# Two attention layers with feed-forward tails: the order of the half quads in layer A, and a tail table of its own for layer B

## The diff under test

In layer A a half quad issues the first transposed score, the two row scores, and the second transposed score, where it issued both transposed scores first. Layer B keeps its order, but within the row scores of both layers the upper half of the rows (r = 1) now comes before the lower. Jobs 10 to 14, which carry the tails of layer B, get a table of their own: the norm's transpose moves from (7, 1) to (9, 0), gates and ups from quads 8 to 13 to quads 10 to 15, and the down projection to quads 1 to 3 of the job after that (jobs 11 to 15), with its residual and the store of the output.

```diff
+TAIL_B = {(5, 1): "out_proj", (9, 0): "norm_mid", (10, 1): "gate0", (11, 1): "up0", (12, 1): "gate1",
+          (13, 1): "up1", (14, 1): "gate2", (15, 1): "up2"}
+LATE_B = {(1, 1): "late_part0", (2, 1): "late_part1", (3, 1): "late_down"}
...
+        self.late = self.job0 > NB + 2
...
-            steps.update(TAIL)
+            steps.update(TAIL if self.job0 < NB + 2 else TAIL_B)
+        if self.late:
+            steps.update(LATE_B)
...
-LOOP_B = (2, 7)
+LOOP_B = (3, 7)
...
+                    if g == 1 and turn.late:
+                        store_out(turn.tail_b - 1, turn.number("late_down"))
-                if turn.tail and turn.tail_layer == LB and turn.job0 < JOBS - 1:
+                if turn.job0 == NB + 1:
                     store_out(turn.tail_b, turn.number("down"))
...
-                for r in range(2):
+                for r in (1, 0):
                     part = slice(SIDE * r, SIDE * r + PROD)
                     mm = nc.tensor.matmul(bank[:, r, 0:keys], qr[part, g, pair, 128 * qt:128 * qt + 128],
...
+            def half_quad(turn, g, kb, pair):
+                unit = J * (QUADS * turn.job + TT * g + kb) + PAIRS * pair
+                group = turn.group_after(g, 2)
+                scores_t(turn.layer, g, kb, PAIRS * pair, unit)
+                if turn.layer == LB:
+                    scores_t(turn.layer, g, kb, PAIRS * pair + 1, unit + 1)
+                if group:
+                    scores(group[0], group[2], kb, pair, G * turn.job + g + 2, turn.job + (g >= 2))
+                if turn.layer == LA:
+                    scores_t(turn.layer, g, kb, PAIRS * pair + 1, unit + 1)
...
-                    scores_t(turn.layer, g, kb, 0, J * quad)
-                    scores_t(turn.layer, g, kb, 1, J * quad + 1)
-                    if group:
-                        scores(group[0], group[2], kb, 0, ahead, turn.job + (g >= 2))
+                    half_quad(turn, g, kb, 0)
...
+                    elif name == "late_down":
+                        residual(turn.tail_b - 1, number)
```

More of the change, by code:

```diff
@@ L62 @@
         (11, 1): "up1", (12, 1): "gate2", (13, 1): "up2", (14, 1): "part0", (15, 0): "part1", (15, 1): "down"}
-PIECES = {"part0": (0, 1), "part1": (1, 2), "down": (2, TT)}
+TAIL_B = {(5, 1): "out_proj", (9, 0): "norm_mid", (10, 1): "gate0", (11, 1): "up0", (12, 1): "gate1",
+          (13, 1): "up1", (14, 1): "gate2", (15, 1): "up2"}
+LATE_B = {(1, 1): "late_part0", (2, 1): "late_part1", (3, 1): "late_down"}
+PIECES = {"part0": (0, 1), "part1": (1, 2), "down": (2, TT),
+          "late_part0": (0, 1), "late_part1": (1, 2), "late_down": (2, TT)}
 TAIL_IN_LAST = {(5, 1): "out_proj", (7, 1): "norm_mid", (8, 1): "gate0", (9, 1): "up0", (11, 1): "gate1",
@@ L96, in __init__ @@
         self.steps = steps
-        whole = [name for _, name in sorted(steps.items()) if not name.startswith("part")]
+        whole = [name for _, name in sorted(steps.items()) if "part" not in name]
         self.order = {name: i for i, name in enumerate(whole)}
@@ L486, in step @@
                     return
-                number = turn.number("down" if name in PIECES else name)
+                number = turn.number("late_down" if name in LATE_B.values() else "down" if name in PIECES else name)
                 if name == "norm_A":
@@ L508, in step @@
                 elif name in PIECES:
-                    down_proj(number, *(PIECES[name] if turn.job0 < JOBS - 1 else ()))
+                    in_pieces = turn.job0 < JOBS - 1 or name in LATE_B.values()
+                    down_proj(number, *(PIECES[name] if in_pieces else ()))
                 elif name.startswith("gate"):
@@ L575, in body @@
                     quad = QUADS * turn.job + u
-                    group = turn.group_after(g, 2)
                     if kb == 0:
                         pe.wait_ge(shift_loaded, 16 * SHIFT_DMAS * (G * turn.job + g + 1))
-                    ahead = G * turn.job + g + 2
-                    scores_t(turn.layer, g, kb, 0, J * quad)
-                    scores_t(turn.layer, g, kb, 1, J * quad + 1)
-                    if group:
-                        scores(group[0], group[2], kb, 0, ahead, turn.job + (g >= 2))
+                    half_quad(turn, g, kb, 0)
                     if turn.job0 or u:
@@ L589, in body @@
                     step(turn, u, 0)
[L590 to L593, removed]
+                    half_quad(turn, g, kb, 1)
                     step(turn, u, 1)
@@ L694, in step @@
                 name = turn.steps.get((u, half))
-                if name is not None and not name.startswith("part"):
+                if name is not None and "part" not in name:
                     number = turn.number(name)
```

## What the kernel has to compute

```python
x = x + attn_a(layernorm(x))     # softmax(q k^T) v, no scale, then w2 and b2
x = x + ffn(layernorm(x))
x = x + attn_b(layernorm(x))     # rope on q and k, scale 1/sqrt(8), causal mask
x = x + ffn(layernorm(x))
# ffn(x) = (silu(x @ wg.T) * (x @ wu.T)) @ wd.T, hidden 384, weights int * 1/127
```

## The kernel as it stood

| | |
|---|---|
| time, median of 3 runs | 978.26 us (976.59 to 978.4) |
| the profiled execution | 976.05 us, span 974.3 us |
| PE (matmul) busy | 855.1 us, 88% |
| DVE busy | 669.6 us, 69% |
| ACT busy | 601.6 us, 62% |
| POOL busy | 276.8 us, 28% |
| granted TensorE clock, mean | 0.94 |
| chain that ended last | PE 65%, issue 15%, ACT 5%, DVE 4% |

### Profiler output for the unedited kernel

One profiled execution on the slowest core, in us unless ns is written; L12 is line 12 of the kernel. 1 busy time (PEld: TensorE's weight loads), 2 busy tenths in 40 slices (PEclk: granted clock), 3 DMA queues, 4 the chain that ended last, 5 costly groups with the idle time before them and its releaser, 6 DMA issues.

```text
span 974.3 us, 21872 instructions
## 1 busy us (share of the span) xinstructions
PE 855.1 (88%) x7232; PEld 349.9 (36%) x7232; DVE 669.6 (69%) x1024; ACT 601.6 (62%) x1290; POOL 276.8 (28%) x371
## 2 busy tenths in 40 slices
PE   2697899999999999899898979979899998989875
PEld 1221122323233332222244444434445354545333
DVE  4687788888887897878866656646666566656413
ACT  1167777777777777777786745635555555655540
POOL 3321231544436345252442525220201111020200
PEclk9579999999999999999999989969989898989897
DMA  5914141235444244424215141421202121112000
GB/s 137 216 37 105 42 99 40 70 70 114 96 93 112 48 97 98 89 51 95 59 29 113 41 109 31 113 53 25 77 24 62 37 62 39 46 39 51 20 20 22
DMA packets 66582, 67.72 MB, mean 70 GB/s; under 512 B 17376, under 2 KB 49120, under 8 KB 66528
## 3 DMA queue, kind: packets, MB, share of 16 engines
q1 hardware_dynamic: 66528, 67.02, 28.8%
HBM read 33.69 MB, written 27.79 MB: 63 GB/s over the span
## 4 chain that ended last, share of the span: by engine, by line
PE 65%; issue 15%; ACT 5%; SPq 5%; DVE 4%; POOL 2%; DMA 2%; POOLq 0%; ACTq 0%; DVEq 0%
PE ps_o L568 18%; PE ps_t L549 14%; PE ps_step L470 9%; PE ps_s L530 6%; PE ps_step L477 4%; PE ps_step L442 3%; ACT probs L690 3%; DVE shift_words L837 2%; PE ps_step L437 2%; PE ps_s L536 2%; PE ps_step L448 2%; PE ps_t L554 2%; SPq L336 1%; SPq L353 1%; SPq L374 1%
## 5 line engine op out<-in xcount | busy, mean ns | idle before, releaser
L837 DVE TENSOR_REDUCE shift_words<-ps_s 128x2 f32<-128x1024 f32 (+3 forms) x512 | 516.1, 1021 | 170.1 <-PE ps_s L536 111.8
L690 ACT ACTIVATE probs<-ps_t 128x512 f32<-128x512 f32 (+3 forms) x1024 | 485.1, 520 | 198.3 <-PE ps_t L554 111.7
L549 PE MATMUL ps_t<-qr,kr 51*128 51x512 bf16 (+3 forms) x1024 | 238.5, 358 | 50.0 <-ACT probs L690 39.3
L568 PE MATMUL ps_o<-probs,vaug 128*32 128x512 f32 (+3 forms) x2048 | 239.6, 541 | 0.5 <-ACT probs L690 0.5
L530 PE MATMUL ps_s<-kr,qr 48*128 48x512 bf16 (+3 forms) x1024 | 215.3, 355 | 12.9 <-DVE shift_words L837 10.6
L549 PEld LDWEIGHTS ps_t<-qr,kr 51*128 51x128 bf16 x1024 | 67.2, 93 | 310.8 <-ACT probs L690 253.2
L1006 POOL TENSOR_TENSOR shift_words<-shift_words 128x16 f32<-128x16 f32 x64 | 13.8, 215 | 298.2 <-DVE shift_words L837 298.2
L554 PE MATMUL ps_t<-halves_b 64*128 64x128 bf16 (+1 forms) x1024 | 86.3, 209 | 0.0
L536 PE MATMUL ps_s<-halves_b 64*128 64x128 bf16 (+1 forms) x1024 | 80.3, 207 | 0.0
L554 PEld LDWEIGHTS ps_t<-halves_b 64*128 64x128 bf16 x1024 | 65.9, 99 | 17.6 <-issue 5.8
L536 PEld LDWEIGHTS ps_s<-halves_b 64*128 64x128 bf16 x1024 | 61.8, 98 | 15.4 <-issue 4.0
(11 more groups left out here) (107 smaller groups left out, 685.1 us busy)
## 6 DMA issues: line engine op xcount, KB each, us to landing
parts_a<-qk_parts_A SPq DMA_DIRECT2D x56, 128.0 KB, 2.5
parts_b<-qk_parts_B SPq DMA_DIRECT2D x56, 128.0 KB, 2.5
qr<-parts_a SPq DMA_DIRECT2D x64, 96.0 KB, 2.6
kr<-parts_a SPq DMA_DIRECT2D x64, 96.0 KB, 2.7
qr<-parts_b SPq DMA_DIRECT2D x64, 96.0 KB, 2.5
kr<-parts_b SPq DMA_DIRECT2D x64, 96.0 KB, 2.5
o_cols<-o_raw SPq DMA_DIRECT2D x256, 16.0 KB
recip_cols<-recip SPq DMA_DIRECT2D x16, 256.0 KB, 3.6
```

Source lines behind the costliest of these rows:

```text
L549: mm = nc.tensor.matmul(bank[:, q0:T], kr[part, g, pair, 128 * kb:128 * kb + 128], qr[part, g, pair, q0:T], start=True, stop=layer == LA)
L568: mm = nc.tensor.matmul(ps_o[OROW * n:OROW * n + OROW, q0:T], vaug[:, g, kb, n, :], probs[:, kb % 2, j, q0:T], start=kb == 0, stop=kb == T ...
L690: nc.scalar.activation(probs[:, kb % 2, j, q0:T], ps_t[j % 2][:, q0:T], ACT.Exp, scale=1.0 if layer == LA else float(DH) ** -0.5).then_inc ...
L837: nc.vector.tensor_reduce(shift_words[:, g % 2, first:first + stride + 1:stride], ps_s[pair][:, :, 0:keys], AX.X, ALU.max, negate=True).th ...
```

## Forecast, written ahead of the run

TensorE was taken to set the pace in both layers, other engines mattering only where it waits for them. Gains 11.8 + 13 + 7 less 4 made 28 us, from 978.3 to 950 us, range 936 to 964.

## Timing with the edit

New time over old: 0.966, so faster.

The changed kernel took 944.15 us (median of 4 runs, 943.09 to 945.45), against 978.09 us before: a ratio of 0.966 (95% interval 0.9645 to 0.9674), about 33 us faster. The forecast was 950 us.

A forecast was written before the change was run, and what follows sets the result against it.

The forecast's parts named there:

- The wait: Layer B, jobs 10 to 14: moving the norm's transpose later removes five TensorE waits for GpSimd's normalised rows, 11.8 us together.
- The half clock: Layer B, behind those five waits: TensorE no longer runs at 1.2 GHz, 13 us counted of up to 16.5 us.
- The moved down projection: Layer B: the same work in quads that had none, counted as nothing.
- Layer A: Row scores between the two transposed scores cover the second wait for ScalarE of a half quad, about 7 us gained.
- The reversed halves: Layer B: row scores start with the mask's half of the rows, so two matmuls run in sequence, perhaps 4 us lost.
- The other side: Rival: layer B's step-free quads 6 to 8 idle TensorE, clock drops, layer A's wait only moves; about 986 us, slower 0.03.

## Afterwards

### Why the prediction was right

The forecast was a gain of 28 us (950 us, 936 to 964) for a measured 33 to 34, from three gains and one cost. The mechanisms of all three gains were right. Two had about the forecast size, a little less; the third was twice the forecast; the cost does not exist. That the sum came within 6 us is in part luck: the tables of layer B brought 20 us where 24.8 had been forecast, the order in layer A 14 where it was 7, and the 4 us of cost were not there.

**The main cause is the wait for the norm in five tails of layer B, with the half clock behind it.** With the new tables alone the kernel took 957.41 us instead of 977.39 (20 us of the 33, ratio 0.9802, 0.9754 to 0.9851), and the five tails together 239.8 us instead of 262.0: TensorE idle for 10.2 us less and busy for 12.0 us less, with the same matmuls. With the norm moved alone it took 964.35 us, 13 us less than before. With the norm's transpose put back to (7, 1) and everything else of the change kept, it took 974.12 us. That gave up 30 us, more than the tables had gained, since in its profiled execution the clock stayed at half for longer than in the kernel before (58.7 us of the five tails against 37.6).

**The wait, forecast 11.8 us.** It is gone: five waits of 2.4 us before, no idle time in front of the transposes after. Its net worth is the 10.2 us of idle time, since TensorE then meets ScalarE: with the tables alone, waits for exponentials in these tails went from 11.0 to 12.3 us.

**The half clock, forecast 13 us.** It cost the 12.0 us of busy time. Before, the granted clock fell to 0.50, that is 1.2 GHz, within the wait of 2.4 us in four tails and 1.5 us behind it in one, and was back after 6.8 us in four tails and 10.2 us in one: 37.6 us in all. (The forecast read 6.6 us from windows that add up to 6.8.) When TensorE ran throwaway matmuls in the wait instead, the clock stayed at 1.00 behind it in all five tails, and in job 12 the work from the transpose on took 4.65 us instead of 7.00: 2.35 us. There TensorE was busy for 244.5 us of the five tails; without five times 3.54 us of throwaway matmuls that is an estimated 226.8, as with the tables alone (226.4). The kernel with the norm put back gives the price once more: two of its tails, with 6.8 and 13.7 us at half clock, took 51.9 and 54.7 us, so 0.4 us for each microsecond. The 12.0 us for the 36.6 us of half clock that went are 0.33. So 13 was a fair size, and holding back a part of the 16.5 us was right, though the reason given (ScalarE) was not all of it. A gate, shown as two pieces, took 2.07 us at half clock and 1.12 at full, nearly double, but four short mask matmuls (760.43 us before, 759.35 us with the throwaway matmuls) took 0.38 and 0.26 us.

The Trainium skill, in "TensorE: Matmul & The Clock Gate", "What's actually happening", says that the throttled state is the default and that activity releases it. The trace agrees in that the same stretch kept 1.00 once the wait was filled. The Trainium skill, in "TensorE: Matmul & The Clock Gate", "Terms", puts the penalty of throttled time at about half of it when the clock is halved. Here it cost less, 0.33 to 0.4.

**The moved down projection, forecast nothing.** No run moves it alone. By itself it seems to be worth nothing: with the norm put back, a tail with 6.8 us at half clock took 51.9 us, about as before (52.2 on average of the four). But it made room, as far as the runs tell. With the norm moved alone and gates and ups pushed together to keep the down projection in its job, the kernel took 964.35 us, 13 us faster and not 20: waits for ScalarE rose to 16.3 us, against 12.3 with the whole tables. Most of the other 7 us would then be what the late norm gains once gates and ups can stay one to a quad; a drop of the clock for 3.4 us in one tail has a part in them.

**Layer A, forecast 7 us.** The order alone took 963.06 us, 14 us less (ratio 0.9854; by its interval 10 to 19 us). The mechanism was the forecast one, row scores run where the second score waits; the size was not. A half quad in which the second transposed score must wait for ScalarE, in the kernel before (251.61 to 252.55 us) and after (243.70 to 244.42 us):

```profile
251.61 0.79 PE L549 MATMUL ps_t<-qr,kr 51*128 51x512 bf16 x2
252.01 0.09 PEld L549 LDWEIGHTS ps_t<-qr,kr 51*128 51x128 bf16 x1 [0.31 <-ACT probs L690]
252.21 0.41 PE L530 MATMUL ps_s<-kr,qr 48*128 48x512 bf16 x2
252.55 0.64 PE L568 MATMUL ps_o<-probs,vaug 128*32 128x512 f32 x4
```

```profile
243.70 0.39 PE L559 MATMUL ps_t<-qr,kr 51*128 51x512 bf16 x1
243.81 0.50 PE L540 MATMUL ps_s<-kr,qr 48*128 48x512 bf16 x2
244.10 0.39 PE L559 MATMUL ps_t<-qr,kr 51*128 51x512 bf16 x1
244.42 0.64 PE L578 MATMUL ps_o<-probs,vaug 128*32 128x512 f32 x4
```

The row scores run inside the wait, and the values are weighed 0.72 us after the first score instead of 0.94. That is 0.22 us. A job of layer A is 1.7 us shorter (58.79 to 57.10 us), as if about eight of its 32 half quads gained this. Where those 1.7 us went shows in TensorE's windows of one such job, from output projection to output projection, before and after (length, PE busy, granted clock, DMA share, GB/s):

```profile
242.68:301.47 58.79, 56.40 (x341) 1.00 0.40 91
```

```profile
234.76:291.86 57.10, 54.86 (x341) 1.00 0.42 94
```

Busy time fell by 1.54 us at the same clock, idle time by 0.15. So the step that failed is the size of this term, 7 us, read from the list of waits: the list shows 22.7 us before and 18.0 after, a difference of 4.7, where 14 were gained. The second score's stall stands in TensorE's busy time (two scores as one piece of 0.79 us where it is 0.39 without a stall) and, as 0.31 us, only with the weight load. In the same layer the waits for the shift rows' DMA grew from 2.4 to 4.6 us and new waits of 1.8 us for VectorE came up, small against the gain.

**The reversed halves, forecast 4 us lost.** They cost nothing and bring nothing. With the order changed alone the five tails of layer B took 262.1 us, against 262.0 before; with the halves put back in the changed kernel it took 945.33 us against 944.15, inside the intervals, and a half quad of layer A took 0.54 us either way. The estimate had no row behind it, and the reason given, that two matmuls on the same half of the rows run one behind the other, left no trace in the time of either layer.

**The other side, forecast 986 us,** was that TensorE runs ahead in quads 6 to 8, which have no steps now, and the clock drops there. It did not: the windows around the transpose of job 12 read 1.00. In the profiled execution two of the five tails still had a drop of 3.4 us each, more than 20 us behind the transpose, and took 49.4 and 49.1 us instead of 47.9. Longer drops came with the norm early and the gates late, at 974.12 us, but there they began at the old wait of 2.4 us or up to 1.4 us behind it.

### What to carry to other kernels

A wait of TensorE is to be priced with the clock behind it: here each 2.4 us of waiting cost about another 2.4 us, because the work behind it ran at half clock, and that shows in the windows' granted clock and in the busy time, not in any list of waits. Moving the step that waits paid, but look at what stands behind it: with the wait left and the gates moved away from behind it, the clock was at half for 58.7 us of the five tails and not 37.6, and with the steps pushed together to make room a third of the gain was missing. Where two products wait for the same engine in turn, put independent work between them, and read its worth from the distance between two fixed instructions, since a stall can hide in a busy piece.

### What had not been expected of the hardware

The same wait of 2.4 us was followed by quite different times at 1.2 GHz: by 6.8 us in four tails and 10.2 us in one where gates came in the next quad, and by 13.7 us in three tails, 10.2 and 6.8 us in one each where only scores did. That the missing gates lengthen it is likely from these ten stretches, but not shown: tails with the same work differed by a factor of two. A float32 matmul of 128 by 512 showed as two pieces and held TensorE for 0.88 us when four ran back to back at full clock (3.54 us), although the list of groups gives 605 ns as the mean of one piece. And which half of the rows comes first in the row scores made no difference, in either layer.
